# Eight landing areas instead of four, and differences taken five groups ahead, in the open part of a graph sum by source

**Profile.** The page is one execution under the profiler, slowest core; times in us unless marked ns, Lnnn a source line. Parts: engine busy times, 40 slices in busy tenths (PEclk is TensorE's granted clock), DMA queues, the critical chain, the costliest instruction groups (busy, mean ns, idle before and its releaser), DMA issues.

```text
span 5293.7 us, 63308 instructions
## 1 busy us (share of the span) xinstructions
PE 3762.0 (71%) x14313; PEld 2757.4 (52%) x14313; DVE 2158.1 (41%) x6009; ACT 1968.5 (37%) x4849; POOL 2942.3 (56%) x2860
## 2 busy tenths in 40 slices
PE   0666669886886999999556666666666666666178
PEld 0444447665666688888533443333443443335167
DVE  8543336664555411111333333333433333334831
ACT  5333333332444522222244444443444444443331
POOL 0677777776000133333277777777377777775413
PEclk9888879998996999999877777878877777778579
DMA  2333448776886244444533333333233333332212
GB/s 80 116 123 123 123 136 246 240 240 198 246 247 218 69 115 108 109 117 110 135 113 106 106 106 106 105 106 98 86 106 106 106 106 105 106 106 69 97 21 31
DMA packets 322629, 660.23 MB, mean 125 GB/s; under 512 B 60683, under 2 KB 142923, under 8 KB 322150
## 3 DMA queue, kind: packets, MB, share of 16 engines
q0 software_dynamic: 148960, 365.25, 23.8%
q1 hardware_dynamic: 173318, 290.95, 18.6%
HBM read 488.94 MB, written 174.87 MB: 125 GB/s over the span
## 4 chain that ended last, share of the span: by engine, by line
POOL 30%; issue 10%; PE 6%; DVE 3%; DMA 1%; ACT 1%; SPq 0%; POOLq 0%; DVEq 0%; ACTq 0%
POOL work L656 30%; PE bank L1769 2%; PE bank L1741 2%; PE bank L1780 2%; DMA conv_rows<-work 0%; DVE small L883 0%; DVE work L1523 0%; PE bank L1802 0%; DVE small L1482 0%; PE bank L1731 0%; DVE work L1557 0%; ACT reg_b L720 0%; SPq L518 0%; DMA out_dram<-work,slot_t 0%; ACT work L720 0%
## 5 line engine op out<-in xcount | busy, mean ns | idle before, releaser
L1821 PE MATMUL bank<-work,reg_a 128*128 x3520 | 1342.0, 526 | 816.4 <-SPq L530 410.0
L656 POOL DMA_INDIRECT work<-conv_rows,tables x1662 | 1571.4, 946 | 618.2 <-issue 505.6
L1821 PEld LDWEIGHTS bank<-work,reg_a 128*128 128x128 f32 x3520 | 822.2, 255 | 1336.2 <-issue 1216.0
L1365 DVE TENSOR_TENSOR reg_b<-reg_b,bank 128x257 f32 x1760 | 744.2, 423 | 1336.7 <-PE bank L1821 1229.7
L617 POOL DMA_INDIRECT messages<-work,small x880 | 888.0, 1009 | 292.7 <-issue 184.8
L837 ACT ACTIVATE reg_a<-reg_a,ones 128x512 f32<-128x512 f32 x440 | 317.7, 722 | 1155.4 <-PE bank L1821 1155.2
L1680 PE MATMUL bank<-reg_b,reg_a 128*128 x1760 | 538.4, 446 | 243.3 <-ACT work L747 219.0
L747 ACT ACTIVATE work<-bank,tables 128x256 f32<-128x256 f32 x880 | 384.1, 473 | 791.7 <-DMA messages<-work,small 409.1
L827 ACT ACTIVATE reg_a<-iota,tables 128x128 f32<-128x128 f32 x1760 | 562.5, 391 | 31.3 <-DVEq L1498 12.8
L1680 PEld LDWEIGHTS bank<-reg_b,reg_a 128*128 128x128 f32 x1760 | 343.7, 213 | 381.8 <-issue 344.0
L638 POOL DMA_INDIRECT residual_rows<-work,slot_t x112 | 177.8, 1588 | 478.6 <-DVE work L1344 307.8
(11 more groups left out here) (347 smaller groups left out, 3937.6 us busy)
## 6 DMA issues: line engine op xcount, KB each, us to landing
reg_b<-messages SPq DMA_DIRECT2D x386, 258.0 KB, 3.5
reg_a<-in_L_ffn_W_dram SPq DMA_DIRECT2D x56, 1024.0 KB, 5.4
b_rows<-messages SPq DMA_DIRECT2D x128, 258.0 KB, 3.2
reg_a<-item_rows SPq DMA_DIRECT2D x110, 256.0 KB
work<-conv_rows,tables POOLq DMA_INDIRECT x1662, 2.7
messages<-work,small POOLq DMA_INDIRECT x880, 3.0
conv_rows<-work SPq DMA_DIRECT2D x14, 896.0 KB, 4.0
reg_b<-in_L_ffn_W_dram SPq DMA_DIRECT2D x8, 1024.0 KB, 11.8
```

What stands on the lines that cost most here:

```text
L656: g.indirect_dma_start(GC[:, u, 0:D], None, table, bass.IndirectOffsetOnAxis(ap=BSRC[:, b_:b_ + 1], axis=0)).then_inc(z(f"conv_in{u // 4}" ...
L1365: v.tensor_tensor(acc, acc, ps[i % 8][:, 0:D + 1], ALU.add).then_inc(z("conv_add"), 1)
L1821: pe.matmul(ps[i % 8][:, 0:D + 1], OHP[:, i % OHR, :], GCf[:, bass.ds(offs[i % 4], D + 1)], start=True, stop=True).then_inc(z(f"{tag}_mm"), 1)
```

**Old kernel.**

- median of 3 runs: 5302.9 us (5300.4 to 5304.16)
- the profiled execution: 5295.34 us, of which the span of the trace is 5293.7 us
- mean granted TensorE clock: 0.842 of full speed
- busy share of the span: PE 71%, PEld 52%, DVE 41%, ACT 37%, POOL 56%
- mean DMA rate: 125 GB/s
- open part of the sum by source: from 1307.07 us (first load issued) to 1619.08 us (last addition done)

**Reference program.**

```python
x = x + _L0_gnn_ref(_layernorm(x, axis=-1), edge_weight, src, dst)

def _L0_gnn_ref(x, values, row, col):        # row is src, col is dst
    msgs = values[:, None] * x[col]
    out = jax.ops.segment_sum(msgs, row, num_segments=N_NODES)
    return out
```

**Modification.** Four landing areas are added in the `work` buffer, behind the one-hot buffers of ACT. In the open part groups alternate between four of the new areas and the four old ones: 115 to 118 go to areas 4 to 7, 119 to 122 to areas 3, 0, 1 and 2, 123 to 126 to 4 to 7 again, and so on. A load waits for the matmuls of the last group that used its area, which is eight groups back (before group 123 it is a group of the first 115, or none). `RELQ` holds the differences of eight groups instead of four. In the open part `s_begin` takes five differences (115 to 119) ahead of the first addition, and `s_quad(q)` takes that of group q + 5. In the first 115 groups nothing is different. Eight semaphores of other stages are merged into four, with the same order of waits, as each new area has a semaphore of its own.

```diff
-        RELQ = tables[:, 5 * NIP + NPR:5 * NIP + NPR + 16]
+        RELQ = tables[:, 5 * NIP + NPR:5 * NIP + NPR + 32]
...
+        QG += [work[:, 16 * P + k * QW:16 * P + (k + 1) * QW] for k in range(4)]
+        assert 16 * P + 4 * QW <= WORK
...
+        def landing(q):
+
+            late = q - EARLY
+            return q % 4 if late < 0 or late % 8 >= 4 else 4 + late % 8
+
+        def landings(q):
+
+            same = [k for k in range(q + 1) if landing(k) == landing(q)]
+            return z(f"sorted_in{landing(q)}"), 32 * len(same)
+
+        def landing_user(q):
+
+            return max([k for k in range(q) if landing(k) == landing(q)], default=None)
+
+        def relative(q, n=4):
+            return RELQ[:, q % 8 * 4:q % 8 * 4 + n]
...
-                if q >= 4:
-                    eng.wait_ge(z("s_mm"), 4 * (q - 3))
+                user = landing_user(q)
+                if user is not None:
+                    eng.wait_ge(z("s_mm"), 4 * (user + 1))
                 for k in range(2):
-                    eng.dma_start(QG[q % 4][:, 2 * k:2 * k + 2, :],
+                    eng.dma_start(QG[landing(q)][:, 2 * k:2 * k + 2, :],
...
-                v.wait_ge(z(f"sorted_in{q % 4}"), 32 * (q // 4 + 1))
-                v.tensor_tensor(RELQ[:, q % 4 * 4:q % 4 * 4 + 4].rearrange("p (k s) -> p k s", s=2),
-                                QG[q % 4][:, :, D + 1].rearrange("p (k s) -> p k s", s=2),
+                v.wait_ge(*landings(q))
+                v.tensor_tensor(relative(q).rearrange("p (k s) -> p k s", s=2),
+                                QG[landing(q)][:, :, D + 1].rearrange("p (k s) -> p k s", s=2),
...
                 s_add(2 * q)
-                if q + 2 < end:
-                    s_relative(q + 2)
+                if q + ahead(q + 1) < end:
+                    s_relative(q + ahead(q + 1))
                 s_add(2 * q + 1)
+
+            def ahead(q):
+                return 2 if q <= EARLY else 5
...
                 s_relative(q)
                 s_onehots(q)
-                s_relative(q + 1)
+                for k in range(1, ahead(q + 1)):
+                    s_relative(q + k)
...
-                pe.wait_ge(z(f"sorted_in{q % 4}"), 32 * (q // 4 + 1))
+                pe.wait_ge(*landings(q))
...
-            ins.then_inc(z("bsrc_t"), 1)
-            pe.transpose(ps[3][:, 0:P], PT[:], IDENT[:]).then_inc(z("par_t"), 1)
+            ins.then_inc(z("side_tr"), 1)
+            pe.transpose(ps[3][:, 0:P], PT[:], IDENT[:]).then_inc(z("side_tr"), 1)
```

More of the change, by code:

```diff
@@ L165, in gnn_program @@
         CSP = tables[:, 5 * NIP:5 * NIP + NPR]
-        RELQ = tables[:, 5 * NIP + NPR:5 * NIP + NPR + 16]
-        assert 5 * NIP + NPR + 16 + 8 * T <= 6144
+        RELQ = tables[:, 5 * NIP + NPR:5 * NIP + NPR + 32]
+        assert 5 * NIP + NPR + 32 + 8 * T <= 6144
         fw1s = tables[:, 0:KC * H].rearrange("p (c h) -> p c h", c=KC)
@@ L199, in gnn_program @@
         RD = ta[:, 24 * P:24 * P + NIT * P // 2].bitcast(BF16).rearrange("p (k j) -> p k j", j=P)
-        MIXT = tables[:, 5 * NIP + NPR + 16:5 * NIP + NPR + 16 + 8 * T].rearrange("p (j t) -> p j t", t=T)
+        MIXT = tables[:, 5 * NIP + NPR + 32:5 * NIP + NPR + 32 + 8 * T].rearrange("p (j t) -> p j t", t=T)
         assert 24 * P + NIT * P // 2 <= NE * KC * H - T * (D + 1) and 24 * P + 8 * T <= NE * KC * H - T * (D + 1)
@@ L421, in quad_loads @@
             for q in range(q0, q0 + n):
-                if q >= 4:
-                    eng.wait_ge(z("s_mm"), 4 * (q - 3))
+                user = landing_user(q)
+                if user is not None:
+                    eng.wait_ge(z("s_mm"), 4 * (user + 1))
                 for k in range(2):
-                    eng.dma_start(QG[q % 4][:, 2 * k:2 * k + 2, :],
+                    eng.dma_start(QG[landing(q)][:, 2 * k:2 * k + 2, :],
                                   msgs[bass.ds(v[2 * (q - q0) + k] * P, 2 * P), :].rearrange("(p s) w -> p s w", s=2)
-                                  ).then_inc(z(f"sorted_in{q % 4}"), 16)
+                                  ).then_inc(landings(q)[0], 16)
         @block.sync
@@ L673, in _ @@
             pool.wait_ge(z("net_mm2"), NT // 2)
-            g.memset(ACCf, 0.0).then_inc(z("acc1_zero"), 1)
+            g.memset(ACCf, 0.0).then_inc(z("acc_zero"), 1)
             for k in range(2):
@@ L753, in _ @@
                     for b_ in range(4):
-                        ins = a.activation(DISTA[:, k, b_, :], IOTA[:], ACT.Abs, bias=RELQ[:, q % 4 * 4 + b_:q % 4 * 4 + b_ + 1],
+                        ins = a.activation(DISTA[:, k, b_, :], IOTA[:], ACT.Abs, bias=relative(q)[:, b_:b_ + 1],
                                            scale=-1.0)
@@ L952, in _ @@
                                         accum_out=CNT[0:EP, 50:51]))
-            v.engine_nop().then_inc(z("counted_d"), 1)
+            v.engine_nop().then_inc(z("counted"), 1)
             for b in range(1, B_ACT):
@@ L956, in _ @@
                                      accum_out=CNT[0:EP, 52 + b:53 + b]))
-            v.engine_nop().then_inc(z("counted_s"), 1)
+            v.engine_nop().then_inc(z("counted"), 1)
             def attributes(st, nblk, j_of, groups, pair):
@@ L1015, in row_out @@
                 ops(to[:, 512:NIP], ps[2][0:to.shape[0], 0:NIP - 512])
-            v.wait_ge(z("totals_d"), 1)
+            v.wait_ge(z("totals"), 1)
             step(v.tensor_copy(ST, ps[0][:, 0:T + 1]))
@@ L1064, in _ @@
             v.engine_nop().then_inc(z("rows_set"), 1)
-            v.wait_ge(z("totals_s"), 1)
+            v.wait_ge(z("totals"), 2)
             step(v.tensor_copy(START1, ps[0][:, 104:104 + T + 1]))
@@ L1226, in s_onehots @@
                 v.tensor_tensor(hots(q), per_column(IOTA[:], 4),
-                                in_columns(RELQ[:, q % 4 * 4:q % 4 * 4 + 4], P), ALU.is_equal).then_inc(z("s_oh"), 1)
+                                in_columns(relative(q), P), ALU.is_equal).then_inc(z("s_oh"), 1)
             offs = [None] * NPR
@@ L1384, in _ @@
             step(v.tensor_tensor(RS1, RS1, RS[:, 0, :], ALU.mult))
-            v.wait_ge(z("par_t"), 1)
+            v.wait_ge(z("side_tr"), 2)
             step(v.tensor_copy(PT[:], ps[3][:, 0:P]))
-            v.wait_ge(z("bsrc_t"), 1)
+            v.wait_ge(z("side_tr"), 1)
             for k in range(0, NBLK, 4 * P):
@@ L1474, in _ @@
                     ln_scale("ln3", c - 1, extra=DO)
-            v.wait_ge(z("acc1_zero"), 1)
+            v.wait_ge(z("acc_zero"), 1)
             step(v.tensor_scalar(ROW_D, ROW_D, (D + 1) / D, None, ALU.mult))
@@ L1493, in _ @@
                 product("c1", 0, t, ZB[:, t % 2, :], GB1B).then_inc(z("lin1"), 1)
-            v.memset(ACCf, 0.0).then_inc(z("acc2_zero"), 1)
+            v.memset(ACCf, 0.0).then_inc(z("acc_zero"), 1)
             for k in range(2):
                 v.wait_ge(*rows_out(k, 2))
-            v.wait_ge(z("acc2_zero"), 1)
+            v.wait_ge(z("acc_zero"), 2)
             v.engine_nop().then_inc(z("conv_ready"), 1)
@@ L1603, in totals @@
                 if tag == "d":
-                    pe.wait_ge(z("counted_d"), 1)
+                    pe.wait_ge(z("counted"), 1)
                 else:
-                    pe.wait_ge(z("counted_s"), 1)
+                    pe.wait_ge(z("counted"), 2)
                     pe.wait_ge(z("a_step"), T - B_ACT)
@@ L1609, in totals @@
                 pe.matmul(ps[0][:, at:at + 52], ONES[:], CNT[:, at:at + 52], start=True, stop=True
-                          ).then_inc(z(f"totals_{tag}"), 1)
+                          ).then_inc(z("totals"), 1)
             row_no = [0]
@@ L1692, in sorted_sum @@
                         b_ = 2 * (pr % 2) + k
-                        pe.matmul(ps[sum_bank(pr)][:, 0:D + 1], hots(q)[:, b_, :], QG[q % 4][:, b_, 0:D + 1],
+                        pe.matmul(ps[sum_bank(pr)][:, 0:D + 1], hots(q)[:, b_, :], QG[landing(q)][:, b_, 0:D + 1],
                                   start=(k == 0), stop=(k == 1)).then_inc(z("s_mm"), 1)
```

**Estimate beforehand.** The open part was taken as bound by a loop from freed area through landing to PE. Start at 1319.6, 3.0 for the clock and 140 x 1.80 put group 256 41.8 us earlier: 5261 us, forecast 5245 to 5272, range 5246 to 5285.

**After the run.** Faster: a run takes 0.97% less time than it did.

The changed kernel takes 5251.4 us in the median of five runs (5245.3 to 5258.0), the kernel before 5304.1 us in five runs (5300.4 to 5305.0): a ratio of 0.9903, 95% interval 0.9889 to 0.9918, that is 44 to 59 us less. The forecast was 5261 us, 42 us less than 5302.9.

What follows compares the result with a forecast made beforehand.

Steps and rivals of the forecast that it cites:

- The stage's gain reaches the end: Expert layer waits for the open part's last addition, so a microsecond saved there is saved at the end.
- The loop that bound the kernel before: Open part: area freed, load, difference, one-hot matrices, matmuls; 6.26 us over three groups, 2.09 us each.
- The next limit, 1.80 us per group: Open part after the change: DMA at 299 GB/s, 1.77 us, plus 0.03 for hand-over losses; ends 1.71 and 1.88.
- SP's 1.71 us: SP's issue of a group's two loads, from six issues in a row: a possible next limit of 1.71 us.
- Rule and row: Loads: the skill's 358 GB/s, 1.48 us per group, was set aside for the trace's 299 GB/s.
- The start: Open part's start: DVE waits for groups 115 to 119, so group 116 starts at 1319.6 instead of 1314.89 us.
- The clock cost: PE's clock at half speed for 6.1 us after restarting at group 116: 3.0 us lost.
- The sum: Group 256's weight load at 1574.6 us against 1616.42, 41.8 us earlier, giving 5261 us.
- Longer landings: Rival: with three groups under way landings take 6.2 us, about 2.0 us per group, 5289 us; chance 0.10.
- DMA at its pace: Rival: loads not sustained much above 244 GB/s, step near 2.12 us, 5303 to 5306 us; chance 0.09.
- Slower by DVE's wait: Rival: DVE's wait for group q + 5 holds up PE's work; landings of 7.0 us give 5316 us; chance 0.05.
- long unbroken runs: Sign of the forecast in the open part's changed profile: SP issues loads in long unbroken runs.

Runs made afterwards that it cites:

- three ahead: The changed kernel with eight landing areas but differences taken three groups ahead instead of five: 5241.5 us, 0.9889 of the kernel before.
- half the products: The changed kernel with the second matmul of every pair cut to 2 of 257 columns: 5254.1 us, 0.9934 of the kernel before.
- with four areas: The changed kernel with only the four old landing areas and differences three groups ahead: 5329.5 us, 1.0057 of the kernel before.

**Why the prediction was right, point by point.**

- **The stage's gain reaches the end.** Yes: nothing from 1575.23 us to the convolution gave any of it back.
- **The loop that bound the kernel before.** Half right. I put it through the landing and ACT at 6.26 us over three groups, 2.09 us each. That loop exists and is no shorter than I had it. From a freed area to the landing of both transfers the trace of the kernel before has 4.3 us in the median (3.5 to 5.7, over the 133 groups of the open part that SP issued as soon as their area was free), where I had put 4.0: SP issues 0.18 us after PE is done, and the second transfer follows the first by 0.53 us, not 0.4. With 2.0 us on PE for the group that frees the area and 2.3 us from landing to PE that is 8.6 us over four groups, 2.15 each. The step that failed is that this loop alone bound the stage. I overlooked a second one without a landing, ACT's, with 1.94 us per group: when the landings no longer hold, the step falls to that and no further. The forecast did not suffer, which was luck, since the change removes both; the same reading would have forecast the full gain for eight areas alone, which gave 0.0062 of the ratio instead of 0.0097.
- **The next limit, 1.80 us per group.** The term that was mis-sized. I took the 299 GB/s of a 5 us burst as the limit of the loads, 1.77 us, and added 0.03. From 118 on the step was (1573.08 - 1330.92)/138 = 1.755 us with PE busy all the time, and with PE relieved the loads kept 310 GB/s. The burst was only four groups, which SP issued 1.5 to 1.9 us apart before it had to wait for PE, so it could not show what DMA can do beyond that. 140 x 0.045 = 6.3 us. SP's 1.71 us was not its limit either: those six issues held one slow step, and at the start of the change SP issued groups 119 to 123 every 1.53 us. With three ahead it kept that pace for nine groups in a row, and the loads followed at 341 GB/s, 1.55 us per group:

```profile
1318.00:1324.00 6.00, 5.96 (x27) 5.24 (x28) 3.95 (x13) 3.13 (x8) 0.00 (x0) 0.97 1.01 341
```

- **Rule and row.** The Trainium skill's figure (HBM Reference, Specifications: about 358 GB/s per core), by which DMA would be no limit here, came nearer than my row: the windows of the profile after have 339 GB/s over 3.4 us at a share of 0.97. The run with half the products agrees that DMA was not the limit. The figure itself was not a ceiling for everything here: just behind the open part of the change, where the sums are written out to HBM, the window reads 386 GB/s:

```profile
1582.00:1592.00 10.00, 2.81 (x13) 2.41 (x13) 9.49 (x51) 6.28 (x15) 0.00 (x0) 0.50 1.09 386
```

- **The start.** 116 started 12.65 us after the first load, forecast 12.53: the chain of DVE's waits was right. The clock cost 1.7 us (3.17 and 2.07 us for 116 and 117, less 1.755 each) instead of 3.0, an error of 1.3.
- **The sum.** Forecast 41.8 us; plus 6.3 and 1.3 is 49.4, and the stage shows 49.3. The medians differ by 52.8 us; the 3.5 us beyond the stage lie within the interval (44 to 59 us) and are not explained.
- **The rivals and the signs.** Longer landings: hardly, 3.6 us in the median against 3.3 in the open part, and the 6.2 us that the prediction feared stood in the first 115 groups. DMA at its pace: no, 305 GB/s. Slower by DVE's wait: not with eight areas; with four areas it is what happens. One sign did not come: SP did not issue in long unbroken runs but waited for PE 102 times, as PE was the limit and not the loads.

**What to carry to other kernels.**

When a stage has no full engine, list every loop in it and price each one with its own rows, also those without a transfer: here two loops of nearly the same length (2.15 and 1.94 us per group) hid one behind the other, the buffers alone kept some two thirds of the gain (0.0062 of 0.0097), and the distance without the buffers turned it into a loss. A wait that is moved ahead in an in-order queue needs buffers enough that it has nearly always been fulfilled, and no more distance than that: three groups ahead did as well as five in the steady part and spared the start. A rate taken from a burst is a limit only if the issuer was waiting for the transfers; here the burst ended because the issuer waited for something else. A term of a loop is best read group by group from the trace: the sum of medians missed 0.3 of the 4.3 us from freed to landed.

**What the hardware showed that I had not expected.**

- The granted clock rose at very different times after PE took up its work. In the change PE worked at half speed (0.50, 1.2 GHz) for 3.8 us, stood still for 4.0 us (its weight loads for 4.7), and was at full speed some 3.8 us after it restarted; with three ahead it was at full speed some 4.4 us after its first work. With half the products it stayed at 0.51 over 68 us, although PE's row was busy for 62.85 of them, and then held 1.00 while its row was busy only 49 of 60 us. No run here tells which part of its work the clock follows.
- More loads in flight lengthened the landings only a little. In the open part a landing took 3.3 us in the median at 244 GB/s before and 3.6 at 305 GB/s after, with the slowest at 5.0 and 5.2.
